# Four splits of Wo placed later in their attention steps on ScalarE and VectorE

## The diff under test

On ACT the two `split_wo_high` of steps 1 and 2 come at the end of the step, behind its copies out of the shared banks, its last exponential and its squares. On DVE the two `split_wo_low` come behind V's low part and the later turned tiles of the step. In step 1 there is neither, so on DVE their place in step 1 stays what it was. `WO_SPLIT_AT = {1: [0, 1], 2: [2, 3]}` is unchanged.

```diff
@@ scalar engine, for s in range(ALL_STEPS)
                 exp(s, 0)
                 for n in SPLIT_AT.get(s, ()):
                     split_high(n)
-                for n in WO_SPLIT_AT.get(s, ()):
-                    split_wo_high(n)
                 rest = middle(s)
                 for f in rest[:1]:
                     if f[0] == "V":
@@
                 for f in rest:
                     if f[0] != "V":
                         square(f)
+                for n in WO_SPLIT_AT.get(s, ()):
+                    split_wo_high(n)
@@ vector engine
                 exp_bias(s, 1)
                 for n in SPLIT_AT.get(s, ()):
                     split_low(n)
-                for n in WO_SPLIT_AT.get(s, ()):
-                    split_wo_low(n)
                 for f in middle(s):
                     if f[0] == "V":
                         lower(f)
                 for j in range(2, keys):
                     flip_low(m, j)
+                for n in WO_SPLIT_AT.get(s, ()):
+                    split_wo_low(n)
                 for f in late(s):
                     lower(f)
```

## The program it belongs to

```
x = x + attn(layernorm(x), Wq, Wk, Wv, Wo, gq, gk)
x = x + ffn(layernorm(x), ...)          # 8 routed experts, top 2, and 2 shared ones

# attn: 16 query heads, 4 key/value heads, head width 128
q = rms_norm((x @ Wq).reshape(B, S, 16, 128), gq)
k = rms_norm((x @ Wk).reshape(B, S, 4, 128), gk)
v = (x @ Wv).reshape(B, S, 4, 128)
attn = softmax(where(causal, q k^T * 128 ** -0.5, -inf))
return (attn @ v).reshape(B, S, 2048) @ Wo
```

## Where the time went without the edit

| | before |
|---|---|
| median of 3 runs | 1115.44 us |
| profiled execution: time / span in the trace | 1117.38 us / 1115.6 us |
| PE busy | 1043.4 us (94%) |
| DVE busy | 773.2 us (69%) |
| ACT busy | 680.1 us (61%) |
| POOL busy | 399.6 us (36%) |
| granted TensorE clock over the span | 0.979 |
| wo_hi on ACT (line 295), 4 pieces | 1.06 us each (median), started 28.3 to 36.0 us |
| wo_lo on DVE (line 423), 4 pieces | 1.32 us each (median), started 29.9 to 38.5 us |

### One profiled run, no edit

The page is one execution under the profiler, slowest core; times in us unless marked ns, Lnnn a source line. Parts: engine busy times, 40 slices in busy tenths (PEclk is TensorE's granted clock), DMA queues, the critical chain, the costliest instruction groups (busy, mean ns, idle before and its releaser), DMA issues. The chain is left out here.

```text
span 1115.6 us, 21863 instructions
## 1 busy us (share of the span) xinstructions
PE 1043.4 (94%) x7360; PEld 959.7 (86%) x7360; DVE 773.2 (69%) x2123; ACT 680.1 (61%) x1439; POOL 399.6 (36%) x485
## 2 busy tenths in 40 slices
PE   6799999999999999999996589999999999999995
PEld 5689888898888888888985469999999999999995
DVE  6777776787667877768775256435446878787874
ACT  6777667776677776677774152334336666666663
POOL 2545544545444455445544000730000232222222
PEclk9899999999999999999998889999999999999998
DMA  9600000000000000000000155973231333232332
GB/s 282 160 1 16 4 12 15 16 16 1 15 15 16 1 16 15 1 16 15 11 11 10 49 216 197 309 277 123 85 127 51 48 47 47 47 47 48 48 48 29
DMA packets 54856, 69.93 MB, mean 63 GB/s; under 512 B 10496, under 2 KB 50944, under 8 KB 53504
## 3 DMA queue, kind: packets, MB, share of 16 engines
q1 hardware_dynamic: 46624, 58.64, 17.0%
q0 software_dynamic: 8160, 10.38, 6.1%
HBM read 43.74 MB, written 25.26 MB: 62 GB/s over the span
## 5 line engine op out<-in xcount | busy, mean ns | idle before, releaser
L261 POOL TENSOR_TENSOR probs<-probs,rinv 128x256 f32<-128x256 f32 (+3 forms) x252 | 176.1, 730 | 180.9 <-DVE rinv L532 180.9
L1412 PE MATMUL gu<-xT_hi,ew_lo 128*128 128x256 f32 x780 | 220.6, 283 | 4.6 <-issue 2.6
L1414 PE MATMUL gu<-xT_hi,ew_hi 128*128 128x256 f32 x780 | 217.6, 279 | 0.0
L1413 PE MATMUL gu<-xT_lo,ew_hi 128*128 128x256 f32 x780 | 217.4, 279 | 0.0
L1062 POOL DMA_INDIRECT out<-y,meta x46 | 71.7, 1559 | 301.1 <-DVE y L1353 294.1
L508 DVE CUSTOM_DVE_ANT_0 probs<-scores,mask 128x256 f32<-128x256 f32 (+3 forms) x252 | 118.9, 489 | 76.8 <-issue 76.7
L340 ACT ACTIVATE probs<-probs,nbias,rq 128x256 f32<-128x256 f32 (+3 forms) x252 | 163.8, 652 | 0.0
L1412 PEld LDWEIGHTS gu<-xT_hi,ew_lo 128*128 128x128 f32 x780 | 147.5, 189 | 9.3 <-issue 9.3
L1413 PEld LDWEIGHTS gu<-xT_lo,ew_hi 128*128 128x128 f32 x780 | 147.5, 189 | 0.0
L1414 PEld LDWEIGHTS gu<-xT_hi,ew_hi 128*128 128x128 f32 x780 | 147.4, 189 | 0.0
L1103 ACT ACTIVATE h<-gu 128x512 f32<-128x512 f32 (+1 forms) x117 | 61.5, 526 | 138.2 <-PE gu L1414 138.2
(11 more groups left out here) (182 smaller groups left out, 2704.8 us busy)
## 6 DMA issues: line engine op xcount, KB each, us to landing
resident<-experts SPq DMA_DIRECT2D x10, 1920.0 KB, 9.0
slots_dram<-rows_out SPq DMA_DIRECT2D x2, 3047.5 KB, 23.9
xb<-slots_dram SPq DMA_DIRECT2D x23, 256.0 KB, 2.8
xb<-x2n_dram SPq DMA_DIRECT2D x16, 256.0 KB, 4.7
out<-y SPq DMA_DIRECT2D x16, 256.0 KB, 2.2
x_tok<-x SPq DMA_DIRECT2D x16, 128.0 KB, 2.4
probs<-Wq SPq DMA_DIRECT2D x8, 256.0 KB, 6.0
wo_raw<-Wo SPq DMA_DIRECT2D x4, 512.0 KB, 8.3
```

Of the source, the lines that this page charges most:

```text
L261: pool.tensor_tensor(row, row, scale, ALU.mult).then_inc(s_probs, 1)
L1412: nc.tensor.matmul(out_, a_lo, b_hi, start=first, stop=False)
L1413: nc.tensor.matmul(out_, a_hi, b_lo, start=False, stop=False)
L1414: return nc.tensor.matmul(out_, a_hi, b_hi, start=False, stop=last)
```

## Expected

TensorE bounds the whole span, but ACT, DVE and PE chains bound steps 1 to 3. Weighing a 2.4 us late start at half clock against 0 to 0.5 us at full clock gave plus 1.4 us: 1116.8 us, range 1114.3 to 1119.3.

## Measured

Change in run time: +0.29%.

The changed kernel took 1118.56 us (median of 15 runs, 1115.01 to 1120.68) against 1115.12 us for the kernel before (15 runs, 1111.25 to 1117.65). The ratio is 1.0029, 95% interval 1.0017 to 1.0042: slower by about 3.2 us.

The account below looks back on a forecast made before the run.

Parts of the forecast that it names:

- Step 1 pays: DVE, step 1: Wo lows wait for highs behind ACT's squares; next row maximum moves 32.36 to about 35.7, some 3.3 us.
- The mix gains 0.8 us, not 3: First mix, step 2: V's low part at about 39.7 instead of 40.47, a 0.8 us gain.
- The clock decides how much remains: After the new hole at 32.3 us: half speed starts next tile some 2.4 us late; full clock, about 0 to 0.5.
- the second pair of lows and the first copy of the mix: Step 2: second lows end near 44.2, first copy from mix moves from 42.95 to about 44.2, 1.3 us later.
- The strongest way to the other side: No half-clock spell left at all: step 3 ends some 0.6 us earlier, at 1114.8 us.

## Looking back

### Why the prediction was right, and what it sized wrongly

The main cause of the loss is the ACT half of the change. VectorE's lows of Wo keep their place in step 1, and its row maxima come behind them; when ACT puts the highs that these lows need behind its squares, VectorE waits for them, 3.12 us in step 1 and 2.76 us in step 2, and TensorE waits for VectorE, 3.44 and 2.27 us. With VectorE's lows moved and ACT's highs left where they were, the kernel took 1112.47 us against 1115.39 before (0.24% faster); with the highs late in both steps as well it was 0.29% slower than before. With VectorE's lows moved and the highs late in step 2 alone it was 0.12% faster than before, with the highs late in step 1 alone level with it (1.0002). Spells of about half clock on TensorE came with these waits and added to the loss: with its holes filled with transposes that nothing reads, the changed kernel was level with the kernel before (1.0000).

- **"Step 1 pays": right.** The prediction had VectorE's lows wait for highs behind the squares and the next row maximum come 3.3 us later. Counted from step 2's first scores on TensorE it came 2.97 us later (5.10 against 2.13 us), and the new hole of TensorE, put at about 3.7 us, was 3.44 us.
- **"The mix gains 0.8 us, not 3": not at the clock that came.** V's low part and the first mix gained nothing: they came 0.08 and 0.26 us later. The prediction took this sum at full clock. The clock fell inside the new hole, to 0.54 over 32 to 36 us, and TensorE made V's projection at about half speed ahead of the mix. With TensorE's holes filled with transposes that nothing reads, the clock stayed at 1.00 there, and the mix came 1.42 us earlier than before (9.65 against 11.07 us).
- **"The clock decides how much remains": right that it falls.** The prediction left it open and priced a fall at 2.4 us in all, no fall at 0 to 0.5 us, and took 1.4 us. It fell, and the loss was about 3.2 us by the ratio, and 3.12 us by the traces from step 2's first scores to the tenth copy of the mix on ACT: more than twice what was forecast. The median, 1118.56 us, lies inside the range of 1114.3 to 1119.3, which was 2.5 us wide to each side. The likeliest outcome by the chances, within 0.2% of before (0.56), did not come by the ratio of 1.0029 (interval from 1.0017); slower by over 0.2% had 0.37.
- **The step that failed: the second pair of lows and the first copy of the mix.** The prediction put the second pair's end so that the first copy comes 1.3 us later. It came 3.51 us later (16.23 against 12.72 us from step 2's first scores). The chain is: half-speed projections of V and Q, so the copy of Q's tokens on ACT is late, so its square is late, and the late highs stand behind that square. With TensorE's holes filled and the clock at 1.00 up to 45 us, the second pair of highs started 2.33 us earlier (10.37 against 12.70 us), and the first copy came 1.18 us later than before: the 1.3 us of the prediction were about right for full clock, and the fall of the clock was left out of them. The prediction priced that fall once, as 2.4 us on the start of the next tile's first step, which came 3.46 us later (23.19 against 19.73 us). It had neither the second hole of 2.27 us, ended by the row maximum that stands behind those lows on VectorE, nor the second half-speed spell behind it. A fall of the clock was one event in the sum; in the trace it is two.
- **The strongest way to the other side** was that no half-speed spell is left. It did not come: the clock that was missing over 28 to 53 us (length of each stretch times what its granted clock lacks to 1.00) rose from 3.40 to 6.79 us. When TensorE's two holes were filled with transposes that nothing reads, the changed kernel was level with the kernel before (1.0000), some 3 us better than unfilled, with 1.68 us of clock still missing. With its one hole filled, the kernel before came to 0.9989 of itself (0.9978 to 1.0001).

How the loss splits between the waits themselves and the clock is not settled. With holes filled in both, the changed kernel is still 2.60 us longer by the traces, from step 2's first scores to the tenth copy of the mix, but 1.68 us of missing clock were left in it, and by the times the two differ by 0.11% with overlapping intervals. The two parts are not separate either: the first spell is part of what made the second pair of highs late, and against the kernel with VectorE's lows moved alone, late highs in both steps cost 6.96 us of that stretch where step 1's alone cost 3.59 and step 2's 1.96. That excess is from one trace of each kernel; by the times it is inside the noise.

On the clock the rows show this: over 32 to 36 us, where the hole of 3.44 us ended, the granted clock was 0.54, near the lower of its two levels, 1.2 GHz, and filling the hole kept it at 1.00. The trace agrees with the Trainium skill, "TensorE: Matmul & The Clock Gate", in "HAM oscillation — how this bites in real kernels": waits between bursts of matmuls let the clock gate fall back, and the next burst starts cold.

### What to carry to other kernels

Moving a producer later on one engine is a move on every engine that consumes it in order: before deferring ACT's work, look at what stands behind its consumer in VectorE's list, here the next row maxima. Splitting the move paid here: deferring the consumer only, behind the operand that TensorE waits for, gave 0.24%, and the same change with the producer deferred too lost 0.29%. And a hole on TensorE is priced with the half-speed stretch that may follow it, which can make the next late thing later still.

### What the runs showed of the hardware that was not expected

**The clock also falls with smaller waits, and not at a fixed point of them.** With VectorE's lows moved alone the largest hole around the first mix was 1.76 us, and the granted clock was still 0.61 in 41 to 45 us. With step 1's highs put back into their old place, holes of 1.53, 1.23, 0.44 and 0.81 us, the last ended at 43.10 us, came with 0.74 in 41 to 45 us and 0.83 in 45 to 49 us. In the kernel before, the clock was still 1.00 in 36 to 41 us, through nearly all of the hole of 4.63 us, and fell as TensorE started again at 41.30 us; in the changed kernel it fell inside the hole of 3.44 us (0.50 from 32.5 us, the hole's end at 34.09 us). What sets the moment no run here shows.

**The clock before step 2 differs from run to run of the same code.** Up to step 1 all these kernels are the same, yet in 22 to 28 us the granted clock was 0.82 in the trace before, 1.00 after and 0.58 with VectorE's lows moved alone, and step 2's first scores start between 28.64 and 31.52 us. Two single profiles a few us apart are therefore compared by a stretch behind that point, not by their spans.

**VectorE and POOL slow each other.** Four scalings of probabilities on POOL took 1.47 us where no low of Wo ran beside them, and 2.52 us where the same instructions ran beside a pair of lows, which took 2.55 us instead of 2.36. In the kernel before (timeline):

```profile
28.82 2.52 POOL L261 TENSOR_TENSOR probs_first<-probs_first,rinv 128x128 f32<-128x128 f32 x4 [7.95 <-DVE rinv L532]
...
31.31 1.98 POOL L244 TENSOR_TENSOR rq<-ssq,power 128x4 f32<-128x4 f32 x1
```

and after the change, where the lows come later:

```profile
27.19 1.47 POOL L261 TENSOR_TENSOR probs_first<-probs_first,rinv 128x128 f32<-128x128 f32 x4 [6.38 <-DVE rinv L532]
...
28.62 1.01 POOL L244 TENSOR_TENSOR rq<-ssq,power 128x4 f32<-128x4 f32 x1
```

The Trainium skill, "SBUF — State Buffer", in "SBUF: two separate sides", says that VectorE's operations with two SBUF inputs and GpSimd's operations that read SBUF take turns on a shared port pair, for a whole instruction each. The rows agree: POOL's four scalings grew by 1.05 us and the small operation behind them (`rq`) by 0.97 us, each a little less than one low (1.18 us, half of the pair's 2.36). In these rows POOL was not what TensorE waited for, so the relief brought nothing. It was elsewhere: with step 1's highs put back, the next step's four scalings took 3.44 us beside the second pair of lows, and TensorE waited 1.23 us for them.
